# Outputs for zero input gathered per token, ranks from bf16 pieces, and routing and norms reordered around a mixture-of-experts loop

## The edit

The seven other experts' zero-input outputs leave the slots. They are summed per expert once (`others`, 8 rows), stored, and Pool gathers one such row per token in the slots; VectorE adds it to the residual there. A token that isn't kept fetches its own expert's output for zero input. The one-hot routes and the affinities are turned as three bf16 pieces each (24 rows), and the rank product is one in bf16. The zero-input products move from the front into the routing. The first part's norm, affinities and places come earlier, the second part's routing stands behind the first two slots' weight copies, the ranks run three slots later, and the statistics and norms of the first two chunks of the next layer stand inside the slot loop.

```diff
-        ohT = h_room[0:E, 0:T * P]
-        affT = sel_room[0:E, T * P:2 * T * P]
-        other_zeros = sel_room[0:E, 0:E * D].rearrange("k (e d) -> k e d", e=E)
+        ohT = h_room[0:3 * E, 0:T * P // 2].bitcast(BF16)
+        affT = sel_room[0:3 * E, T * P:T * P + T * P // 2].bitcast(BF16)
+        oh3 = sb("oh3", [P, T, 3, E], BF16)
+        aff3 = sb("aff3", [P, T, 3, E], BF16)
         not_own = sb("not_own", [E, E])
-        every_zero = sb("every_zero", [E, D])
-        zero_out = sb("zero_out", [P, D])
+        others = sb("others", [E, D])
...
             for g in range(C_GROUPS):
-                if g % C_PART_GROUPS == 0:
-                    sp.wait_ge(c_sent[g // C_PART_GROUPS], 16 * C_TILES)
+                h, k = c_part(g)
+                if k == 0:
+                    sp.wait_ge(c_sent[h], 16 * C_TILES[h])
                 if g == C_GROUPS - 1:
                     sp.wait_ge(c_xt, 1)
                 sp.dma_start(c_rows_of(g), c_dram(xg_d, g)).then_inc(slot_load[g], 16)
-                if g == C_PART_GROUPS - 1:
-                    sp.wait_ge(c_zout, 1)
+                if g == C_PART_GROUPS[0] - 1:
+                    sp.wait_ge(c_z, 1)
+                    sp.dma_start(others_d, others[:]).then_inc(c_zrow, 16)
                     for h in range(len(C_PARTS)):
-                        sp.dma_start(y_d[h][C_ZERO:C_ZERO + 1], zero_out[0:1, :]).then_inc(c_zrow, 16)
+                        sp.dma_start(y_d[h][C_ZERO[h]:C_ZERO[h] + E], G0[:]).then_inc(c_zrow, 16)
...
+            def norm_of_part(h):
+
+                at = slice(C_PARTS[h].start, C_PARTS[h].stop)
+                pool.wait_ge(c_sq, C_PARTS[h].stop)
+                pool.tensor_tensor(xnm[:, at], xsq[:, at], power[:, 1:2].to_broadcast([P, C_TILES[h]]), ALU.pow).then_inc(pow_done, 1)
+
             for b in range(B):
                 if b + KEYS_AHEAD < B:
                     spread_keys(b + KEYS_AHEAD)
+                if b == B - 1:
+                    rstd_of(EARLY)
+                    norm_of_part(0)
+                pool.wait_ge(pow_asked, b + 1)
+                pool.tensor_tensor(hv[:], hv2[:], power[:, 0:1].to_broadcast([P, 2 * NH]), ALU.pow).then_inc(pow_done, 1)
                 if chunk_behind(b + 1) is not None:
                     rstd_of(chunk_behind(b + 1))
-                if b == B - 1:
-                    rstd_of(EARLY)
-                pool.wait_ge(pow_asked, b + 1)
-                pool.tensor_tensor(hv[:], hv2[:], power[:, 0:1].to_broadcast([P, 2 * NH]), ALU.pow).then_inc(pow_done, 1)
             rstd_of(EARLY + 1)
-            for part in C_PARTS:
-                at = slice(part.start, part.stop)
-                pool.wait_ge(c_sq, part.stop)
-                pool.tensor_tensor(xnm[:, at], xsq[:, at], power[:, 1:2].to_broadcast([P, C_TILES]), ALU.pow).then_inc(pow_done, 1)
-
             pool.wait_ge(c_zero, 16 * len(C_PARTS))
             for h, part in enumerate(C_PARTS):
                 pool.wait_ge(c_rows, h + 1)
                 for t in part:
                     pool.indirect_dma_start(out=xg_d[h], out_offset=bass.IndirectOffsetOnAxis(ap=to_row[:, t:t + 1], axis=0),
                                             in_=XN[:, t, :], in_offset=None).then_inc(c_sent[h], 16)
+                    if t == min(5, C_CUT - 1):
+                        norm_of_part(1)
...
-            pool.wait_ge(c_zrow, 16 * len(C_PARTS))
+            pool.wait_ge(c_zrow, 16 * (1 + len(C_PARTS)))
+            pool.wait_ge(c_split, len(C_PARTS))
+            for h, part in enumerate(C_PARTS):
+                pool.wait_ge(c_sent[h], 16 * C_TILES[h])
+                for t in part:
+                    pool.indirect_dma_start(out=XN[:, t, :], out_offset=None, in_=others_d,
+                                            in_offset=bass.IndirectOffsetOnAxis(ap=e_row[:, t:t + 1], axis=0)).then_inc(token_back[t // CT], 16)
+            early = C_CUT // CT
             slots_are_stored(0)
-            for c in range(2):
+            for c in range(early):
+                pool.wait_ge(c_badd, c + 1)
                 fetch_tokens(c, range(CT))
+            for c in range(early):
+                rstd_of(c)
             slots_are_stored(1)
-            for c in range(2):
-                fetch_tokens(c + 2, range(CT - 1))
-                rstd_of(c)
-                fetch_tokens(c + 2, range(CT - 1, CT))
-            for c in range(2, C):
-                scale_and_offset(c)
+            pool.wait_ge(c_badd, C)
+            fetch_tokens(early, range(CT))
+            for c in range(early, C):
+                if c + 1 < C:
+                    fetch_tokens(c + 1, range(CT - 1))
+                if c < 2:
+                    rstd_of(c)
+                else:
+                    scale_and_offset(c)
+                if c + 1 < C:
+                    fetch_tokens(c + 1, range(CT - 1, CT))
...
-                act.activation(affT[:, c * CW:(c + 1) * CW], ps[6][0:E, :], ACT.Copy)
-                act.activation(ohT[:, c * CW:(c + 1) * CW], ps[7][0:E, :], ACT.Copy).then_inc(c_turned, 1)
-
-            for c in range(C - 1):
+                act.activation(affT[:, c * CW:(c + 1) * CW], ps[ROUTE_BANK[c][0]][0:3 * E, :], ACT.Copy)
+                act.activation(ohT[:, c * CW:(c + 1) * CW], ps[ROUTE_BANK[c][1]][0:3 * E, :], ACT.Copy).then_inc(c_turned, 1)
...
+                if n in (1, 2):
+                    copy_routes(n + 1)
...
-            pe.wait_ge(a_add, C)
-            pe.wait_ge(c_gb, 1)
-            pe.wait_ge(s_w2, 16)
-            for e in range(E):
-                for k in range(FK):
-                    last = pe.matmul(A_OUT[0:E, 0:D], gz[:, e, k, :], w2[:, e, k, :], start=(e == 0 and k == 0),
-                                     stop=(e == E - 1 and k == FK - 1))
-            last.then_inc(c_g0, 1)
...
             def turn_routes(c):
-                if c >= 1:
+                pe.wait_ge(c_split, 1 + int(c * CT >= C_CUT))
+                if c % 2 == 1:
                     pe.wait_ge(c_turned, c)
-                for src, bank in ((aff, 6), (oh, 7)):
+                for src, bank in zip((aff3, oh3), ROUTE_BANK[c]):
                     for i in range(CT):
-                        last = pe.transpose(ps[bank][0:E, i * P:(i + 1) * P], src[:, c * CT + i, :], ident)
+                        last = pe.matmul(ps[bank][0:3 * E, i * P:(i + 1) * P], src[:, c * CT + i].rearrange("p a e -> p (a e)"), ident_b[:],
+                                         start=True, stop=True)
                 last.then_inc(c_turn, 1)
 
             pe.wait_ge(b_dec, R)
             pe.wait_ge(b_ct, R)
-            turn_xn(0)
-            turn_xn(1)
+            for c in range(C_CUT // CT):
+                turn_xn(c)
             affinities(0)
-            turn_xn(2)
             totals(0)
-            pe.wait_ge(b_num, 2 * B - 1)
+            pe.wait_ge(c_gb, 1)
+            pe.wait_ge(s_w2, 16)
+            for e in range(E):
+                for k in range(FK):
+                    last = pe.matmul(ps[5][0:E, 0:D], gz[:, e, k, :], w2[:, e, k, :], start=(e == 0 and k == 0),
+                                     stop=(e == E - 1 and k == FK - 1))
+            last.then_inc(c_g0, 1)
+            for c in range(C_CUT // CT, C):
+                turn_xn(c)
+            affinities(1)
+            pe.wait_ge(c_g0c, 1)
+            pe.matmul(ps[2][0:E, 0:D], not_own[:], G0[:], start=True, stop=False)
+            pe.matmul(ps[2][0:E, 0:D], ones[0:E, 0:E], col("b2")[0:E, :], start=False, stop=True).then_inc(c_mean, 1)
             turn_routes(0)
-            turn_xn(3)
-            affinities(1)
-            turn_routes(1)
             totals(1)
             pe.wait_ge(c_sum, 1)
-            pe.matmul(ps[2][:, 0:1], ones[:], asum[:], start=True, stop=True).then_inc(c_mean, 1)
-            pe.wait_ge(c_others, 1)
-            pe.matmul(ps[3][0:1, 0:D], ones[0:E, 0:1], every_zero[:], start=True, stop=True).then_inc(c_zsum, 1)
-            turn_routes(2)
-            turn_routes(3)
+            pe.matmul(ps[3][:, 0:1], ones[:], asum[:], start=True, stop=True).then_inc(c_mean, 1)
+            turn_routes(1)
             keep_busy(ps[0], 10)
...
             def ranks(t):
-                pe.wait_ge(c_turned, t // CT + 1)
-                if t == 0:
-                    pe.wait_ge(c_expert, 2)
+                pe.wait_ge(c_turned, C if t < 2 else t // CT + 1)
                 if t >= 2:
                     pe.wait_ge(c_cnt, t - 1)
                 q0 = (t // 2) * S
...
-                    pe.matmul(o, hS[:, n % 2, k, :], w2[:, bass.ds(e, 1), k, :], start=(k == 0), stop=False)
-                pe.matmul(o, ones[0:E, :], other_zeros[:, bass.ds(e, 1), :], start=False, stop=True).then_inc(c_y, 1)
+                    last = pe.matmul(o, hS[:, n % 2, k, :], w2[:, bass.ds(e, 1), k, :], start=(k == 0), stop=(k == FK - 1))
+                last.then_inc(c_y, 1)
...
-                if n < T:
-                    ranks(n)
-                if n == 1:
```

(206 more changed lines are left out.)

19 lines of the change are left out of this document (7 added, 12 removed).

## The program it belongs to

```python
def L0_ffn(inputs, waff, W1, b1, W2, b2, affinity_threshold):   # B=4, S=256 per sequence, D=128, E=8, F=512
    num = jnp.einsum('bsd,ed->bse', inputs, waff)
    x_norm = jnp.linalg.norm(inputs, axis=-1, keepdims=True)
    w_norm = jnp.linalg.norm(waff, axis=-1)
    aff = num / (x_norm * w_norm[None, None, :] + 1e-09)
    cap = floor(S * sigmoid(aff.mean() - affinity_threshold)), clipped to 4..S
    tcr = one_hot(argmax(softmax(aff)), E)
    ranks = argsort(argsort(-aff, axis=1), axis=1)
    masks = moveaxis(tcr * (ranks < cap), -1, 0)
    def body(acc, expert):
        W1e, b1e, W2e, b2e, me = expert
        xi = inputs * me[..., None]
        h = gelu(xi @ W1e + b1e)
        return acc + (h @ W2e + b2e)
    return scan(body over the 8 experts)

x = x + L0_attn(layernorm(x)); x = x + L0_xattn(layernorm(x), ctx, ctx)
x = x + L0_ffn(layernorm(x))
x = x + L1_attn(layernorm(x)); x = x + L1_xattn(...); x = x + L1_ffn(layernorm(x))
```

## Where the time went without the edit

| quantity | before |
|---|---|
| time, median of 3 | 634.27 us (632.5 to 636.97) |
| the profiled execution, its span | 635.02 us, 633.1 us |
| busy: TensorE, VectorE, ScalarE, Pool | 516.3, 352.9, 250.9, 228.5 us |
| mean granted TensorE clock | 0.901 of full speed |
| 135 to 145 us: TensorE busy, granted clock | 7.20 of 10 us, 0.50 |
| 161 to 212 us: TensorE, VectorE, ScalarE busy | 50.41, 21.88, 21.51 of 51 us |
| 212 to 248 us: TensorE, VectorE, ScalarE busy | 35.98, 10.82, 17.75 of 36 us |

### Profiler output for the unedited kernel

How to read it: one execution, slowest core, us unless ns; L and a number is a source line. 1 busy time by engine, 2 the same in 40 slices (tenths; PEclk the granted TensorE clock), 3 DMA queues, 4 the chain that set the end, 5 groups by cost and what they waited for, 6 DMA issues and landing times.

```text
span 633.1 us, 13967 instructions
## 1 busy us (share of the span) xinstructions
PE 516.3 (82%) x5024; PEld 398.8 (63%) x5024; DVE 352.9 (56%) x1154; ACT 250.9 (40%) x548; POOL 228.5 (36%) x326
## 2 busy tenths in 40 slices
PE   3787998646999999878889999899868586899960
PEld 1456876534677898546656666666544476899950
DVE  3744478876434423566156666657553275656572
ACT  5745554422543454765414434334313123233310
POOL 5447087227400220711013333333227440517513
PEclk9998999955999999998999999999876597699985
DMA  9995000001683121101300111101102340145322
GB/s 297 267 329 172 0 2 1 2 0 38 161 50 54 33 57 31 36 2 57 147 1 1 19 20 18 10 10 19 18 8 48 116 76 18 51 114 146 90 71 79
DMA packets 120374, 42.21 MB, mean 67 GB/s; under 512 B 76946, under 2 KB 117780, under 8 KB 119572
## 3 DMA queue, kind: packets, MB, share of 16 engines
q1 hardware_dynamic: 117092, 34.83, 23.3%
q0 software_dynamic: 3072, 6.30, 3.5%
q10 hardware_dynamic: 144, 0.20, 0.2%
HBM read 24.14 MB, written 17.17 MB: 65 GB/s over the span
## 4 chain that ended last, share of the span: by engine, by line
PE 61%; DVE 18%; issue 6%; POOL 5%; ACT 5%; DMA 2%; DVEq 0%; POOLq 0%; ACTq 0%
PE bank L1592 8%; PE bank L1345 5%; PE bank L1410 5%; PE bank L1357 5%; PE bank L1453 4%; PE bank L1608 4%; PE bank L1515 3%; PE bank L1501 3%; DVE first_max_of L2074 3%; PE bank L1436 2%; POOL hv L749 2%; PE bank L1395 2%; PE bank L1358 2%; PE bank L1324 2%; PE bank L1456 1%
## 5 line engine op out<-in xcount | busy, mean ns | idle before, releaser
L797 POOL TENSOR_SCALAR_AFFINE_SELECT score_room<-score_room 128x256 f32<-128x256 f32 x128 | 48.2, 409 | 125.3 <-ACT score_room L1032 125.3
L1032 ACT ACTIVATE score_room<-bank 128x1152 f32<-128x1152 f32 (+1 forms) x43 | 48.3, 1123 | 104.8 <-PE bank L1504 104.8
L1592 PE MATMUL bank<-sel_room 128*128 128x128 f32 x424 | 62.3, 294 | 1.1 <-issue 1.0
L1592 PEld LDWEIGHTS bank<-sel_room 128*128 128x128 f32 x424 | 56.3, 207 | 3.4 <-issue 1.5
L968 ACT ACTIVATE h_room<-bank,scan_room 128x128 f32<-128x128 f32 x120 | 34.4, 370 | 46.4 <-PE bank L1345 46.4
L2061 DVE TENSOR_REDUCE first_max_of<-bank 128x3 f32<-128x384 f32 (+1 forms) x43 | 23.9, 556 | 51.6 <-PE bank L1456 51.6
L819 POOL DMA_INDIRECT w_room<-part_outputs,f_rows x32 | 31.2, 975 | 41.9 <-DMA part_outputs<-sel_room 33.0
L811 POOL DMA_INDIRECT part_rows<-XN,f_rows x32 | 31.5, 983 | 39.4 <-DVE f_rows L2024 31.2
L774 POOL DMA_INDIRECT XN<-slot_outputs,from_row x16 | 16.0, 1000 | 80.1 <-DVE from_row L1915 50.4
L1076 ACT ACTIVATE h_room<-bank 128x256 f32<-128x256 f32 x53 | 20.4, 384 | 56.5 <-PE bank L1592 56.5
L1608 PE MATMUL bank<-ctxT,h_room 128*128 x212 | 35.4, 292 | 6.6 <-DVE h_room L2128 6.3
(11 more groups left out here) (306 smaller groups left out, 1176.1 us busy)
## 6 DMA issues: line engine op xcount, KB each, us to landing
w_room<-in_w SPq DMA_DIRECT2D x2, 2048.0 KB, 11.4
part_outputs<-sel_room SPq DMA_DIRECT2D x11, 256.0 KB, 2.7
scan_room<-in_w SPq DMA_DIRECT2D x1, 2048.0 KB, 8.4
slot_rows<-OV SPq DMA_DIRECT2D x2, 960.0 KB, 16.9
part_rows<-OV SPq DMA_DIRECT2D x2, 960.0 KB, 9.6
score_room<-slot_rows SPq DMA_DIRECT2D x6, 256.0 KB, 3.7
slot_outputs<-XNT SPq DMA_DIRECT2D x6, 256.0 KB, 2.8
w_room<-part_rows SPq DMA_DIRECT2D x6, 256.0 KB, 4.6
```

The lines of the kernel that those rows point to most:

```text
L797: last = pool.affine_select(cells, cells, [[0, 2], [1, P]], ALU.is_ge, 0.0, base=0, channel_multiplier=-1)
L1032: act.activation(pT[:, v % RING, 0:n, :], banks(3, n)[:, :, 0:CUT], ACT.Exp, scale=-float(AD) ** -0.5).then_inc(e_p, 1)
L1592: last = pe.matmul(ps[n % 2][:, k * P:(k + 1) * P], w12_now[:, n % 2, k * P:(k + 1) * P], turned, start=True, stop=True)
```

## A guess before measuring

TensorE was taken to limit the slot loop, and latency the stretch ahead of it. 6 + 12 + 7 + 4 - 5 = 24, plus one microsecond for the transition: 634 - 25 = 609 us, between 601 and 621.

## Measured

Change in run time: -3.8%.

The changed kernel takes 611.01 us (median of 4 executions, 608.09 to 614.24), against 635.62 us for the kernel before beside it. The ratio is 0.9616, with a 95% interval of 0.9548 to 0.9684, a gain of 24.6 us.

A forecast was written before the change was run, and what follows sets the result against it.

The forecast's parts named there:

- Front: Ahead of the attention scores: the zero-input products, 7.08 us of the chain, leave; about 6 us gained.
- Bias product: In each of 30 slots 0.41 us goes, 12 us; a slot without rank shrinks from 2.4 to 1.98 us.
- Ranks: In the slot loop, 16 ranks of 0.62 us in float32, 10 us; bf16 pieces take a quarter, gaining 7 us.
- A microsecond from the transition between ranks and output products: In the slot loop: this transition gets lighter, one more microsecond gained.
- Routing: Ahead of the loop: Pool's first scatter could start near 138 instead of 145.76 us; of 8 us, 4 counted.
- Stalls in the loop: In the slot loop: 5 us charged, with VectorE given residual additions, statistics and norms of half the tokens there.
- Pool's 16 added gathers: On Pool during the slot loop: 16 more gathers of about 1.27 us, hidden beside the slots.
- The slower outcome named beforehand: In the loop, VectorE's six waits of 6.4 us hold back weight copies: 38 us, 642 us; chance of slower 0.02.
- Behind the loop: After the slot loop: the filler and the three projections stay, so nothing is gained.

## Review

### Why the prediction was right, and which terms were off

The forecast was 609 us, from 601 to 621, and 611.01 us was measured. The main cause is as foreseen: TensorE follows itself through the slot loop, and its work in each of the 30 slots became shorter. The loop took 87.65 us before and 72.56 after, 15.1 of the 23.9 us between the profiled spans. Most of it is the small product that added the other experts' outputs for zero input in every slot: with this bias product alone left out of the old kernel, and nothing else touched, the loop shrank by 15.0 to 72.62 us. With the ranks alone put back to float32 in the new kernel, it grew to 78.52 us.

- **Front, expected 6 us.** 5.93 us in the profiles: the scores start at 59.37 instead of 65.30 us, right behind VectorE's last gate work at 59.18. These are the 32 products that make the experts' outputs for zero input, moved from there into the routing. With them put back the scores started at 65.25 us and the kernel took 616.97 us. Not all of the 6 us more are the move's: up to the first slot it is worth 3.5 us, as the products cost 2.4 us in the routing, and 4.2 us stand behind the loop, where the two kernels don't differ.
- **Bias product, expected 12 us.** Too small: 15.0 us. The forecast priced the product alone, 0.41 us, and a slot without a rank at 1.98 us. But the hidden product behind it also fell, from 1.09 to 0.89 us, and such a slot took 1.79 us. In the old kernel with only this product left out, 29 times 0.41 and 28 times 0.20 make 17.5 us, of which new waits (1.3 us) and slower groups behind them took 2.5 us back.
- **Ranks, expected 7 us, from a quarter of the time.** 6.0 us in the loops with and without the bf16 pieces. The rank went from 0.62 us in float32 to 0.21 us in bf16, a third. The Trainium skill, page "FP8 and Floating Point Precision", section "TensorE Precision Notes", says that true float32 takes four passes through the array. The trace agrees with the direction, and the measured factor here is three, for one bf16 product with 24 rows in place of a float32 product with 8.
- **A microsecond from the transition between ranks and output products.** This step missed: the output product behind a rank still takes 1.09 us, as before. The transition that vanished is the one behind the bias product.
- **Routing, expected 4 of 8 us.** 1.35 us measured, the stretch from the scores to the first slot. The rows did come sooner, by about 3.7 us counted from the scores: those of the first slots landed at 160.1 us before and at 150.5 us after, the scores having started at 65.30 and 59.37. But TensorE wasn't there to take them. In its order stands a run of filler products ahead of the loop, to which the forecast gave no price. It ended 0.3 us behind the landing before, and 2.7 us behind it after (4.05 us at a granted clock of 0.52, to 153.18 us). A version without this filler wasn't tried, so what it would give is not shown. On the way to the rows two costs were foreseen and one was small: the second part's norm stands behind six scatters on Pool, and its input, behind the zero-input products (9.78 us at a granted clock of 0.72), came only 1.32 us later than the scatters were through. In another run with these products in place the clock was 0.88, and the same stretch took 92.71 us (59.32 to 152.03), 3.6 us less than before the change. So of the first slot's start some 2 us go with the clock granted in the routing.
- **Stalls in the loop, expected 5 us.** 5.2 us, in part by luck. With the additions of the gathered rows, the statistics and the norms moved behind the loop, the loop took 67.36 us and the kernel 603.89 us, and the next layer's first projection came no later behind the loop's end. But 1.6 of the 5.2 us are products that ran at a granted clock of 0.54 behind the waits; in the kernel with the zero-input products in the front the same waits left the clock at 1.00, and its loop stood 3.6 us above 67.36. Nor is it only waiting: ahead of TensorE's first wait VectorE did 2.2 us of additions and statistics between two weight copies and waited for no row, and 1.20 us of waiting for gathered rows comes in ahead of the second.
- **Pool's 16 added gathers, expected hidden.** These fetch the summed zero-input outputs for the tokens of each tile. They ended at 184.7 us, 17.8 us before Pool was let on to the next ones. The slower outcome named beforehand, in which VectorE waits six times for gathered rows and the loop loses 38 us, didn't come: the loop lost 5.2 us, and one wait of 1.20 us for rows has a part in it.
- **Behind the loop, expected nothing.** 1.5 us less. The four other kernels that were run differ by more there (382.3 to 386.5 us over all), so no cause is claimed. The granted clock over that stretch was 0.89 before and 0.91 after.

The terms of the loop nearly add up: 15.0 for the bias product and 6.0 for the ranks, less 5.2 of stalls, make 15.8, against 15.1 measured. That the total is within 2 us of the forecast rests partly on misses that cancel: 3 us too little for the bias product and 1.5 too little behind the loop, against 2.7 too much for the routing, 1 for the ranks and 1 for the transition.

### What to carry to other kernels

Where TensorE follows itself without gaps, as in this loop, a small product costs its own time and can cost a share of the product behind it, so read the price from the slots with and without it. Here summing the constants once and adding them outside took 0.41 + 0.20 us from a slot and 15.0 us from the loop. Before work is moved into a loop to fill another engine's gaps, look at what stands behind it in that engine's order: here additions, statistics and one wait for gathered rows on VectorE held back the weight copies, while the same work beside the key projections behind the loop delayed the next layer's first projection by nothing (12.96 against 12.95 us behind the loop's end). Work moved off one path must be priced where it lands: 7.08 us of products in the front were 9.78 us in the routing, at a lower granted clock. And when a path gets shorter, look at what was hidden beside it: the filler products then ended 2.7 us behind the rows they were to bridge to.

### What the hardware showed that was not expected

A product group can be slower behind one of another shape. The same eight matmuls took 1.09 us behind the bias product or a rank, whose operands have 8 or 24 rows, and 0.89 us behind their own kind, in all six kernels. It isn't so behind every other shape: in the kernel with float32 ranks a group behind float32 products of 128 rows and 8 columns took 0.89 us (159.85 us). The cause isn't settled.

TensorE's clock fell in the middle of a busy loop. In the changed kernel two waits of 1.08 and 2.50 us, with 2.0 us of products between, were followed by a stretch at 0.54 of full speed, near the lower of its two levels, 1.2 and 2.4 GHz. Its two groups took 2.04 and 1.58 us instead of 1.13 and 0.89, 1.6 us lost. The stretches of the changed kernel; busy us and counts of TensorE, its weight loads, VectorE, ScalarE and Pool, then the granted clock, the DMA share and GB/s:

```profile
212.00:215.50 3.50, 2.40 (x20) 2.05 (x18) 1.64 (x7) 1.54 (x7) 2.14 (x2) 1.00 0.18 43
215.50:218.00 2.50, 0.01 (x1) 0.04 (x1) 1.73 (x11) 0.35 (x2) 1.01 (x1) 0.99 0.00 0
218.00:221.60 3.60, 3.60 (x18) 3.60 (x19) 1.52 (x6) 1.14 (x4) 0.00 (x0) 0.54 0.02 5
221.60:225.00 3.40, 3.40 (x33) 3.39 (x31) 2.21 (x7) 1.73 (x7) 0.00 (x0) 1.00 0.26 77
```

In the run with the zero-input products in the front, nearly equal waits of 1.08 and 2.39 us were followed by full speed, and the groups took 1.13 and 0.89 us; its loop was 70.95 us, 1.6 less. In the run with float32 ranks waits of only 1.00 and 2.25 us were followed by 0.55. So the length of the waits alone doesn't decide it, and what does is not shown. First the run with the zero-input products in the front, then the one with float32 ranks:

```profile
219.00:221.50 2.50, 0.11 (x2) 0.05 (x1) 1.73 (x11) 0.46 (x2) 1.01 (x1) 1.00 0.00 0
221.50:224.50 3.00, 3.00 (x27) 3.00 (x28) 2.41 (x8) 1.14 (x4) 0.00 (x0) 1.00 0.02 5
```

```profile
222.80:226.40 3.60, 3.60 (x18) 3.60 (x19) 1.53 (x7) 1.14 (x4) 0.00 (x0) 0.55 0.02 5
```

The Trainium skill, page "TensorE: Matmul & The Clock Gate", section "What's actually happening", says of the clock that "the default state is throttled, and activity releases the throttle"; the trace agrees, with 0.54 granted behind the waits and 1.00 from 221.6 us on, after busy products.
